# The second pair's router scores by expert, with a copy and a turning matmul

### What is the reference?

```
x = x + L0_ffn(L0_conv(x))            # grouped conv of 9 taps, then a gated FFN with LoRA, 1024 -> 2752 -> 1024
h = einsum('boi,bih->boh', agg_w, x) + agg_b     # weights mixed of 8 per sample by a small softmax ("attention")
flat   = h.reshape(B * 64, 1024)
logits = flat @ router_weight.T + router_bias    # 64 experts
scores = softmax(logits)
topk_w, topk_idx = top_k(scores, 8)
w_dense = zeros(T, 64) with topk_w at topk_idx
x = x + flat * sum(topk_w) + w_dense @ expert_bias
```

### Which lines change?

Pair 1's scores are made as pair 0's are. Part 2's four tiles are scored by expert ahead of the FFN's last two matmuls, in place of the bias matmul and one tile by row; parts 3 and 4 follow behind `mix_turned`. ScalarE copies the result to `scoreT` ahead of `exps(1)`, and the bias matmul and the turning matmul are between the two `turn_back`s of pair 1. The function `scores` goes.

```diff
--- before.py
+++ after.py
@@ -439,6 +439,10 @@
                 act.activation(fl[:, p, d * BANK:(d + 1) * BANK], ps[:, flat_bank(p, d), :], ACT.Identity, bias=agb[:, p:p + 1])\
                     .then_inc(flat_ok, 1)
 
+            def keep_scores(p):
+                act.wait_ge(scoreT_ps, p + 1)
+                act.activation(scoreT[:], ps[:, router_bank(p), 2 * P:3 * P], ACT.Copy).then_inc(scoreT_ok, 1)
+
             def exps(p):
                 act.wait_ge(max_ok, p + 1)
                 act.activation(ex[:, p], ps[:, router_bank(p), EXP:2 * EXP], ACT.Exp, bias=sm[:, p, 0:1],
@@ -493,8 +497,7 @@
             act.activation(ebH[:], ebn[:], ACT.Copy).then_inc(ebH_ok, 1)
             turned(0)
             turned(1)
-            act.wait_ge(scoreT_ps, 1)
-            act.activation(scoreT[:], ps[:, router_bank(0), 2 * P:3 * P], ACT.Copy).then_inc(scoreT_ok, 1)
+            keep_scores(0)
             flat(0, 0)
             flat(0, 1)
             exps(0)
@@ -502,6 +505,7 @@
             round_weights(0)
             turned(3)
             turned(4)
+            keep_scores(1)
             exps(1)
             flat(1, 0)
             flat(1, 1)
@@ -913,14 +917,6 @@
                 pe.wait_ge(score0_ok, p + 1)
                 pe.matmul(ps[:, router_bank(p), EXP:2 * EXP], B("ident"), score0[:, p], start=True, stop=False)
 
-            def scores(n, own=slice(None)):
-                p, _, tiles, _ = part(n)
-                pe.wait_ge(flT_ok, n + 1)
-                for t in tiles[own]:
-                    ins = pe.matmul(ps[:, router_bank(p), EXP:2 * EXP], flT[:, p, t, :], rwT[:, t, :], start=False, stop=(t == LT - 1))
-                if t == LT - 1:
-                    ins.then_inc(lg_ps, 1)
-
             def scores_by_expert(n):
 
                 p, _, tiles, _ = part(n)
@@ -932,7 +928,7 @@
                     ins.then_inc(scoreT_ps, 1)
 
             def scores_by_row(p):
-                pe.wait_ge(scoreT_ok, 1)
+                pe.wait_ge(scoreT_ok, p + 1)
                 score_bias(p)
                 pe.matmul(ps[:, router_bank(p), EXP:2 * EXP], scoreT[:], C("stack"), start=False, stop=True).then_inc(lg_ps, 1)
 
@@ -1052,19 +1048,18 @@
             scores_by_row(0)
             second(1, 1, range(1, FULL))
             turn_weights(0)
-            score_bias(1)
-            scores(2, slice(0, 1))
+            scores_by_expert(2)
             for half in range(2):
                 second_ends(1, 1, half)
             bias_mix(0)
             bias_mix(1)
             mix_turned(3)
             mix_turned(4)
-            scores(2, slice(1, None))
-            scores(3)
-            scores(4)
-            for d in range(ND):
-                turn_back(1, d)
+            for n in (3, 4):
+                scores_by_expert(n)
+            turn_back(1, 0)
+            scores_by_row(1)
+            turn_back(1, 1)
             keep_warm(WARM_TAIL, mix_bank(2))
             turn_weights(1)
             for n in range(2, len(PARTS)):
```

### Where does the old version spend its time?

The page is one execution under the profiler, slowest core; times in us unless marked ns, Lnnn a source line. Parts: engine busy times, 40 slices in busy tenths (PEclk is TensorE's granted clock), DMA queues, the critical chain, the costliest instruction groups (busy, mean ns, idle before and its releaser), DMA issues.

```text
span 95.3 us, 1875 instructions; the slowest of 8 cores (93.8 to 95.3 us)
## 1 busy us (share of the span) xinstructions
PE 88.1 (92%) x752; PEld 75.1 (79%) x752; DVE 62.3 (65%) x130; ACT 47.6 (50%) x92; POOL 11.8 (12%) x23
## 2 busy tenths in 40 slices
PE   5999999998889999999999999999999999999530
PEld 5999776487778999989989895775768779789420
DVE  0083422628999798799987997979174700873880
ACT  5112445589567678597997558900000236313800
POOL 7100000012000000000000000029896000000000
PEclk9999999999999999999999999999999999999975
DMA  2988999999999999996000000000000000005015
GB/s 26 303 142 182 297 303 205 300 402 300 299 311 318 346 347 292 349 347 249 22 7 0 0 0 0 0 0 7 0 0 0 0 0 0 0 0 220 0 39 188
DMA packets 5296, 13.83 MB, mean 145 GB/s; under 512 B 756, under 2 KB 1656, under 8 KB 5288
## 3 DMA queue, kind: packets, MB, share of 16 engines
q1 hardware_dynamic: 5144, 13.45, 46.3%
q10 hardware_dynamic: 144, 0.26, 0.8%
HBM read 12.66 MB, written 1.05 MB: 144 GB/s over the span
## 4 chain that ended last, share of the span: by engine, by line
issue 42%; PE 16%; DMA 13%; SPq 12%; POOL 9%; DVE 3%; ACT 1%; DVEq 1%; POOLq 0%
DMA pc<-packC 13%; PE ps L898 4%; POOL mixed L339 3%; SPq L280 3%; SPq L287 3%; POOL mixed L341 2%; SPq L298 2%; POOL mixed L343 2%; PE ps L920 2%; SPq L294 2%; PE ps L875 1%; PE ps L951 1%; POOL agg L346 1%; PE ps L877 1%; PE ps L876 1%
## 5 line engine op out<-in xcount | busy, mean ns | idle before, releaser
L822 PE MATMUL ps<-xsH,wL 128*128 128x256 f32 x88 | 23.4, 289 | 0.0
L823 PE MATMUL ps<-xsH,wH 128*128 128x256 f32 x88 | 22.4, 278 | 0.0
L828 PE MATMUL ps<-xsL,wH 128*128 128x256 f32 x88 | 17.3, 277 | 0.0
L822 PEld LDWEIGHTS ps<-xsH,wL 128*128 128x128 f32 x88 | 16.5, 188 | 0.9
L823 PEld LDWEIGHTS ps<-xsH,wH 128*128 128x128 f32 x88 | 16.5, 188 | 0.0
L828 PEld LDWEIGHTS ps<-xsL,wH 128*128 128x128 f32 x88 | 13.3, 188 | 0.0
L409 ACT ACTIVATE hr<-ps 128x256 f32<-128x256 f32 x22 | 8.3, 381 | 8.5 <-PE ps L828 7.0
L531 DVE TENSOR_TENSOR wL<-wraw,wH 128x1024 fp32r<-128x1024 f32 x9 | 11.0, 1224 | 1.9 <-ACT wH L396 1.7
L434 ACT ACTIVATE flT<-ps 128x512 f32<-128x512 f32 (+1 forms) x5 | 2.5, 509 | 16.1 <-PE ps L898 16.0
L396 ACT ACTIVATE wH<-wraw 128x1024 fp32r<-128x1024 f32 x10 | 10.5, 1051 | 0.0
L745 PE MATMUL ps<-warm 128*128 128x128 bf16 x110 | 9.5, 263 | 1.0 <-POOL warm L322 1.0
(11 more groups left out here) (149 smaller groups left out, 140.9 us busy)
## 6 DMA issues: line engine op xcount, KB each, us to landing
wraw<-w SPq DMA_DIRECT2D x10, 512.0 KB, 12.3
w2raw<-w SPq DMA_DIRECT2D x7, 512.0 KB, 18.7
out<-fl SPq DMA_DIRECT2D x3, 256.0 KB, 2.3
pc<-packC SPq DMA_DIRECT2D x1, 596.0 KB, 12.8
xq<-xq SPq DMA_DIRECT2D x2, 264.0 KB, 5.0
xq<-xq SPq DMA_DIRECT2D x4, 132.0 KB, 5.1
wraw<-w SPq DMA_DIRECT2D x2, 256.0 KB, 8.3
ebn<-eb SPq DMA_DIRECT2D x1, 512.0 KB, 18.4
```

Of the source, the lines that this page charges most:

```text
L822: pe.matmul(to, lo, xsH[:, f], start=(f == 0 and m == 0 and not last), stop=False, skip_group_check=True)
L823: pe.matmul(to, hi, xsH[:, f], start=False, stop=False, skip_group_check=True)
L828: ins = pe.matmul(to, wH[:, i % WRING, at:at + P], xsL[:, f], start=False, stop=(last and f == FT - 1), skip_group_check=True)
```

### How fast was the old version?

| | before |
|---|---|
| time, 3 runs, us | 99.25 median (98.56, 99.25, 127.18) |
| profiled execution, span of the slowest core, us | 95.3 (the cores: 93.8 to 95.3) |
| granted clock, mean, slowest core | 0.982 |
| PE busy | 88.1 us, 92% |
| DVE busy | 62.3 us, 65% |
| ACT busy | 47.6 us, 50% |

### Faster or slower?

Run time went up by 0.59%.

| | before | changed |
|---|---|---|
| time, median of 8 runs each, us | 99.33 | 99.72 |
| ratio to before, 95% interval | | 1.0059 [1.0032, 1.0086] |
| measured once more, median us | 97.05 | 97.72 |
| ratio there | | 1.0071 [1.0052, 1.0091] |
| profiled execution: its time; slowest span, us | -; 95.3 | 99.24; 97.5 |

What follows compares the result with a forecast made beforehand. It took the tail's serial chain of waits as the bound: VectorE's maximum of the logits starts at 88.21 in place of 87.74, a path 0.45 us longer, which on 99.25 gives about 99.6 us, range 98.6 to 100.6.

Steps and rivals of the forecast that it cites:

- The tail is serial, so what delays the logits delays the end.: In the tail, engines hand on one small result with nothing to hide a wait; all that follows the logits moves along.
- Fewer and cheaper matmuls don't help, because the last flT copy sets the start.: Before pair 1's logits: 14 loads of 0.117 us go; the four tiles left can't end before the last flT copy.
- Copy, handoffs and bias matmul add 0.45 us.: Behind the last scores: a ScalarE copy of 0.28 us, two handoffs and the waiting bias matmul; path 0.45 us longer.
- Four tiles by expert take the place of one by row and the bias, at about the same cost.: Ahead of the FFN's end: the swap of these matmuls on TensorE was claimed to cost about the same.
- The way to slower by over 2%, a clock that falls before the last mix.: Granted clock falls before the bias mix: some 2 us of matmuls take twice as long, about 101.6 us; slower-by-2% chance 0.05.

### Why was the prediction right, and which step of it missed?

The prediction was 99.6 us, from a sum that put 0.45 us on top of 99.25; measured were 99.72 us, a ratio of 1.0059 [1.0032, 1.0086], and 1.0071 [1.0052, 1.0091] when it was measured once more. The main cause is that the second pair's logits now come 0.78 us later on every core, and everything that ends the kernel hangs on them. Of that, 0.45 us is the trip over ScalarE (its copy of the scores, the two handoffs and the bias matmul behind it), and 0.33 us is the block of four tiles' scores by expert ahead of the FFN's end. The prediction had the first and put the second at nothing. That 99.6 came so near is in part luck: a shift of 0.45 us was forecast and one of 0.78 us happened, and the stated range, 98.6 to 100.6 us, holds both. The sum was also rounded down twice: its terms give 88.21 - 87.74 = 0.47 us, and 0.45 on 99.25 is 99.70.

- **The tail is serial, so what delays the logits delays the end.** Right. The logits' maximum came 0.78 us later, measured from a common mark (the start of ScalarE's copy of the first pair's scores), and VectorE's last sums 0.76 us.
- **Fewer and cheaper matmuls don't help, because the last flT copy sets the start.** Right. TensorE's weight loads in that stretch fell from 14 (1.64 us) to 8 (0.40 us), and the engine waited 0.22 and 0.25 us for the two flT copies instead.
- **Copy, handoffs and bias matmul add 0.45 us.** Right in size. From the first flT copy to the maximum it took 2.40 us in place of 1.95, and each term came out: 0.54 us from the last flT copy's end to the scoreT copy (0.56 forecast), 0.28 for the copy, 0.05 for the handoff and 0.70 to the maximum. Without the copy, and with the turn back behind the scores, it took 1.94 and the kernel's ratio fell to 1.0021. With the bias matmul put ahead of the last scores, 0.23 us of it went. Whether the copy alone, without the turn back that ran level with it, would make the whole 0.45 us, no run shows.
- **"Four tiles by expert take the place of one by row and the bias, at about the same cost."** This step missed. Counted by their loads they do cost the same (eight of 0.053 us, four of about 0.11). But their weights are 64 columns wide between weights of 128, and TensorE stood idle 0.29 us ahead of them and 0.17 us behind: 1.02 us in place of 0.68. The trace of the kernel before held the warning: the same idle time of 0.17 us stood behind pair 0's scores by expert. With those weights made 128 columns wide the idle time was gone; with the block added to the kernel before, it cost 0.78 us, both gaps included. Moving it behind the FFN's end brought the maximum 0.49 us forward and the changed kernel to a ratio of 1.0030. The line of the kernel before that holds the warning:

```profile
78.13 0.86 PEld L908 LDWEIGHTS ps<-pb,flT 128*128 128x128 f32 x8 [0.17 <-issue]
```

- **The way to slower by over 2%, a clock that falls before the last mix.** It happens, but it is small. In a second profile of the changed kernel the granted clock fell to half under the last bias mix on four of eight cores and cost those up to 0.46 us, not 2: the mix's six matmuls, counted as some 2 us of work, run 1.2 us at the full clock. The kernel before kept the clock there on all eight cores of its profile. The fall is hardly part of the loss: in ten runs of the changed kernel a core with the low mean clock that goes with it was the slowest in one, by 0.2 us.

The lower clock of 40 to 60 us in the first profile of the changed kernel (0.86) isn't a cause: in the second it was 1.00, and the kernel lost as much.

The trace's 0.78 us is a little more than the 0.59 and 0.69 us of the ratios, but within both intervals (up to 0.85 and 0.88 us), and when both kernels were measured once more the slowest core's span was 0.78 us longer on average.

### What carries over to other kernels?

In a serial tail, count the handoffs and what must wait behind them, not the matmuls: here matmuls at less than half the cost lengthened the path by 0.45 us, because their result needs a copy by another engine before the sum is finished. Before moving a few matmuls with narrow weights between wide ones, look in the trace for idle time marked "issue" on both sides of such a group, and charge it to the move; here the block that stood between such gaps made 0.33 of the 0.78 us. Where the chain of waits names the instruction ahead on the same engine, look for a second releaser that is level with it before moving either.

### What did the hardware show?

- A group of weights of 64 columns between groups of 128 cost TensorE 0.29 us of idle time ahead and 0.17 us behind, the same on all cores of the five traces with the block there; 0.17 us also where wide loads followed such a group in the tail. The size is not a constant: early in the kernel before, between groups with other operands, it was 0.17 us ahead and 0.39 us behind.

```profile
17.68 0.20 PEld L772 LDWEIGHTS ps<-pb,cs 128*128 128x128 f32 x2 [0.39 <-issue]
18.05 0.63 PEld L780 LDWEIGHTS ps<-xT,ashT 128*64 128x64 f32 x8 [0.17 <-issue]
19.06 0.30 PEld L837 LDWEIGHTS ps<-h1T,pa 128*128 128x128 f32 x2 [0.39 <-issue]
```

- The loads themselves follow each other every 0.053 us at 64 columns in alternating halves (16 in 0.85 us) and every 0.11 us at 128 columns (eight in 0.89 us from the first to the load behind them), for matmuls of 128 moving columns in float32.
- The tail is timed to 0.01 us: from the copy of the first pair's scores to the maximum of the second pair's logits it was 9.49 or 9.50 us on all eight cores before and 10.26 or 10.27 in two profiles after, so 0.2 us steps can be read from it that the kernel's own time doesn't resolve.
- The granted clock can fall in the last microseconds on some cores and not on others of one execution, with the same work on all: loads of 0.19 us became 0.33 us from about 90.7 us on in one core, and another core kept 0.19 until its end. The four cores on which it fell started VectorE's last sums 0.17 to 0.46 us later for it.
